# Moving a depthwise convolution from TensorE to GpSimd, and the expert weight loads from GpSimd's queue to ScalarE's, in a state-space and mixture-of-experts layer

## The chip, the cores and the metric

One Trainium2 chip; the same program runs on its 8 cores, each on its own sequence of 4096 tokens, with no exchange between them. The metric is the device time of the slowest core in microseconds (us), less is better. PE is TensorE, PEld its weight load, DVE VectorE, ACT ScalarE, POOL GpSimd, SP SyncE.

## The reference

One layer: out = x + ssm(xn) + moe(xn), with xn the layer norm of x (4096 x 1024 per core). Cut to what matters:

```python
zxbcdt = u @ in_proj_w.T
z, xBC, dt_raw = zxbcdt[..., :2048], zxbcdt[..., 2048:2048 + 2304], zxbcdt[..., -64:]
xBC = conv_general_dilated(xBC.transpose(0, 2, 1), conv_w, (1,), [(3, 3)],
                           feature_group_count=2304)        # depthwise, 7 taps
xBC = silu((xBC + conv_b[None, :, None]).transpose(0, 2, 1))
x, BC = xBC[..., :2048], xBC[..., 2048:]
y = ssd(...)            # forward and backward scan, 32 heads of 64, state 64
skip = x * repeat(x @ fc_D_w.T + D_param, 64)
y = rms_norm(y_fw + y_bw + skip) * norm_w * silu(z)
ssm = y @ out_proj_w.T
# moe: 8 experts, top 2 by the gate; every expert is computed on every token
h = relu(einsum('td,ehd->eth', xn, W1) + b1)                # 1024 -> 2048
moe = einsum('eto,te->to', einsum('eth,eoh->eto', h, W2) + b2, comb)
```

The convolution works on 2304 channels: each output is the sum of 7 products along time, with weights of its own per channel.

## The kernel before

**Stages.** At the start POOL's DMAs cast all weights from f32 in the inputs to bf16 in scratch memory (lines 348 to 353). The first part of the kernel then goes over 32 tiles of 128 tokens, the second (tile_b and tile_c, lines 1080 to 1318) goes over the tiles backwards for the backward scan, the norm, the gate and the output projection. The change touches only the first part and the constants it uses.

**A tile of the first part.** tile_head(i) (line 401) takes tile i through the layer norm, its transposes and the expert gate, and then through the input projection in 9 groups of columns (line 538), whose weights come in by SP as sb_win, one load per group. The channels of xBC end with channels on partitions in sb_asm, as 18 blocks of 128 channels x 134 positions: 128 tokens and 3 neighbours on either side. The neighbours on the right come from the next tile, so the copies at lines 607 and 610 complete tile i-1's blocks only when tile i's projection is over. conv_ssd(i-1) (line 618) follows: convolution, silu, transposes, the step sizes, and for both directions d of the scan four quarters q of 8 heads each.

**The convolution.** For each of the 18 blocks, each of four groups of 32 channels and each of 7 taps, one matmul of a 32x32 diagonal matrix of weights (sb_cdw, from the host's convd) by the block shifted by k accumulates in a bank of pbig (line 628); ACT's silu takes the bank to sb_xifm (blocks 0 to 15, line 637) or sb_bcfm (16 and 17, line 644). Transposes at 657 and 678 and the product with fcdw at 697 read the results.

**The MoE.** ffn(st) (line 986) computes the experts for a stage of four tiles (512 tokens). It is a generator of steps. Per expert: two halves of w1, each one load of 2 MB to sb_wA (line 1014) and 4 steps of 16 matmuls 128x512 (line 1024) with relus on ACT (line 1030); then two halves of w2, each one load of 2 MB (line 1043) and 4 steps of 16 matmuls (line 1053), accumulated by DVE (line 1061). sb_wA has two buffers; a load waits until the last matmul on its buffer, two halves before, is done.

**What sets the order.** The program is recorded by Bld (line 26) as one list of operations, and each engine gets its own in the order of recording, with semaphore waits ahead; there is no scheduler. tile_head and conv_ssd yield numbers, and the loop at line 1335 lets ffn take that many steps at each yield: 2 and 9 in a tile's head, then 21 in conv_ssd (1 after each of the two waves of transposes, 1 before the scan, 1 at the start of each direction, 2 in each quarter). The convolution's own yields give 0. A stage's ffn runs between the four tiles of the next stage; the first four tiles have none, and the last stage's ffn runs alone.

POOL's queue in the first part holds nothing but the weight loads; ACT's holds the activations and one load of sb_xt per tile.

Of the kernel before, what the change touches and what calls it, by code (L numbers as in the profile page):

```python
# [170 lines left out]
def build(nt):  # L171
# [446 lines left out]
    def conv_ssd(c):  # L618
# [4 lines left out]
        for ch in range(18):  # L623
            bank = "b%d" % (ch % 4)
            mm = None
            for bb in range(4):
                for k in range(7):
                    mm = b.t(lambda e, ch=ch, k=k, bb=bb, ar=ar: e.matmul(  # L628
                        pbig[32 * bb:32 * bb + 32,
                             (ch % 4) * 512:(ch % 4) * 512 + 128],  # L630
                        sb["cdw"][32 * bb:32 * bb + 32, ch, k, :],
                        sb["asm"][ar, 32 * bb:32 * bb + 32, ch, k:k + 128],
                        start=(k == 0), stop=(k == 6),
                        tile_position=(32 * bb, 32 * bb)),
                        waits=asm_ok + (bw(bank) if (k == 0 and bb == 0) else []))
            if ch < 16:
                ev = b.s(lambda e, ch=ch, rr=rr: e.activation(
                    sb["xifm"][rr, :, ch, :],
                    pbig[:, (ch % 4) * 512:(ch % 4) * 512 + 128], AF.Silu,
                    bias=sb["cbc"][:, ch:ch + 1]),  # L640
                    waits=[mm, sget(("xifm_free", rr))])
                S[("xifm_ch", rr, ch)] = ev
            else:
                ev = b.s(lambda e, ch=ch, rr=rr: e.activation(
                    sb["bcfm"][rr, :, ch - 16, :],
                    pbig[:, (ch % 4) * 512:(ch % 4) * 512 + 128], AF.Silu,
                    bias=sb["cbc"][:, ch:ch + 1]),
                    waits=[mm, sget(("bcfm_free", rr))])
                S[("bcfm_ch", rr, ch - 16)] = ev
# [788 lines left out]
```

How the kernel before makes its waits and increments, by code:

```python
        def run(eng):  # L83
            waited = {}
            for e, fn, waits, inc, incn in self.ops:
                if e != engname:
                    continue
                for s, v in waits:
                    if waited.get(s, 0) < v:
                        eng.wait_ge(self.handles[s], v)
                        waited[s] = v
                ins = fn(eng)
                if inc is not None:
                    ins.then_inc(self.handles[inc], incn)
```

## Time and profile before

| | |
|---|---|
| median of 2 timed runs | 10118.24 us (10001.32 to 10235.17) |
| the profiled execution, its own time | 9978.68 us |
| its span, slowest core | 9977.1 us (cores 9950.3 to 9977.1) |
| PE busy | 6687.1 us, 67% |
| PEld busy | 3720.8 us, 37% |
| DVE busy | 3452.1 us, 35% |
| ACT busy | 2138.2 us, 21% |
| POOL busy | 501.6 us, 5% |
| mean granted TensorE clock | 0.815 |

The span runs from the first to the last instruction of the slowest core. Busy time of PE counts pipelined matmuls and isn't the same as PE at its peak. The first 800 us are the weight casts, the tiles of the first part end near 8000 us, the last stage's MoE near 8430, and the rest is the second part. Lines named here and below are those of the kernel before; in the changed kernel the ones behind the convolution are 7 higher.

### The profile page before, as it was taken

Reading aid. Unit: us, or ns where it says so; the run is one execution under the profiler, and the core shown is the slowest. Engines: PE = TensorE matmul, PEld = TensorE weight load, DVE = VectorE, ACT = ScalarE, POOL = GpSimd, SP = SyncE. Lnnn points to the kernel's source line nnn. Section 1 sums busy time; section 2 is a strip of 40 time slices with the busy share of each in tenths; the row PEclk is TensorE's granted clock in tenths of the full one; section 3 lists DMA queues with packets and bytes.
Section 4 is the critical chain, followed back from the end, with each engine's and each line's share of the span. In section 5 each row is a group of like instructions: output and inputs, shape, how many; then the busy total and the mean of one; then the engine's idle time right before and its main releaser. Section 6 shows DMA issues by size and latency. Waiting matters only on the chain.

```text
span 9977.1 us, 138956 instructions; the slowest of 8 cores (9950.3 to 9977.1 us)
## 1 busy us (share of the span) xinstructions
PE 6687.1 (67%) x52856; PEld 3720.8 (37%) x52856; DVE 3452.1 (35%) x6659; ACT 2138.2 (21%) x5086; POOL 501.6 (5%) x412
## 2 busy tenths in 40 slices
PE   0004568887787888788878887887888698433343
PEld 0003434444444445444444444444444443111111
DVE  0003343333333333333433333333333411444444
ACT  0001112222222222222222222222222211222222
POOL 0000000000000000000000000000000000111111
PEclk9995568888888888888888888888888799666666
DMA  9993223333343443333333333433443244222221
GB/s 112 111 117 106 86 84 122 126 126 118 131 132 119 141 130 125 121 119 125 126 117 120 126 126 121 132 129 121 135 136 121 70 137 163 75 77 85 77 75 66
DMA packets 568396, 1143.21 MB, mean 115 GB/s; under 512 B 39289, under 2 KB 387833, under 8 KB 565202
## 3 DMA queue, kind: packets, MB, share of 16 engines
q0 software_dynamic: 141632, 623.23, 23.2%
q1 hardware_dynamic: 412290, 460.76, 15.0%
q10 hardware_dynamic: 13824, 50.34, 1.5%
q8 instruction: 435, 7.13, 0.3%
q14 instruction: 215, 1.76, 0.1%
HBM read 1113.03 MB, written 183.64 MB: 130 GB/s over the span
## 4 chain that ended last, share of the span: by engine, by line
PE 60%; DVE 11%; DMA 9%; another core or an unknown queue 7%; ACT 6%; issue 5%; POOL 2%; ACTq 0%; DVEq 0%; SPq 0%; POOLq 0%
PE pbig L1024 16%; PE pyd L1053 11%; PE pyo L1053 9%; DMA sb_win<-win_b 7%; PE pbig L628 7%; PE pbig L575 2%; PE pbig L549 2%; PE pyd L1295 2%; DVE sb_acc L1061 1%; PE pbig L811 1%; ACT sb_mall L829 1%; PE pyo L1295 1%; PE pmed L485 1%; PE pbig L817 1%
## 5 line engine op out<-in xcount | busy, mean ns | idle before, releaser
L1024 PE MATMUL pbig<-sb_xnfm,sb_wA 128*128 128x512 bf16 x8192 | 1942.3, 395 | 128.2 <-ACT sb_mall L829 52.5
L1024 PEld LDWEIGHTS pbig<-sb_xnfm,sb_wA 128*128 128x128 bf16 x8192 | 811.4, 101 | 1156.0 <-issue 316.3
L1030 ACT ACTIVATE sb_hb<-pbig,sb_b1cc 128x512 bf16<-128x512 f32 x1024 | 703.7, 687 | 2247.1 <-PE pbig L1024 2061.2
L1053 PE MATMUL pyd<-sb_wA,sb_hb 128*128 128x512 bf16 x4096 | 1080.7, 424 | 10.4 <-DVE sb_expdtm L777 10.4
L1053 PE MATMUL pyo<-sb_wA,sb_hb 128*128 128x512 bf16 x4096 | 962.5, 390 | 0.0
L829 ACT ACTIVATE sb_mall<-pbig,sb_naltm 128x128 bf16<-128x128 f32 x2048 | 557.3, 383 | 1522.5 <-PE pbig L811 1207.8
L628 PE MATMUL pbig<-sb_asm,sb_cdw 32*32 32x128 bf16 x16128 | 653.1, 276 | 82.9 <-issue 55.8
L628 PEld LDWEIGHTS pbig<-sb_asm,sb_cdw 32*32 32x32 bf16 x16128 | 640.1, 119 | 91.7 <-issue 91.7
L1053 PEld LDWEIGHTS pyd<-sb_wA,sb_hb 128*128 128x128 bf16 x4096 | 432.4, 107 | 598.4 <-issue 226.4
L1053 PEld LDWEIGHTS pyo<-sb_wA,sb_hb 128*128 128x128 bf16 x4096 | 401.5, 101 | 481.1 <-issue 47.1
L463 PE MATMUL pyd<-sb_idf,sb_xnt 128*128 128x128 f32 x128 | 57.2, 447 | 763.7 <-DVE sb_xnt L447 700.6
L549 PE MATMUL pbig<-sb_win,sb_xnfm 128*128 128x512 bf16 x1024 | 273.5, 416 | 341.8 <-DMA sb_win<-win_b 310.8
L840 DVE COPY_PREDICATED_SCALAR sb_mall<-sb_mskz,sb_zc 128x512 bf16 x512 | 358.9, 744 | 411.6 <-ACT sb_mall L829 404.8
L575 PE MATMUL pbig<-sb_xnfm,sb_win 128*128 128x128 bf16 x4608 | 341.5, 239 | 175.3 <-DMA sb_win<-win_b 149.4
L582 DVE CAST sb_asm<-pbig 128x128 bf16<-128x128 f32 x576 | 169.4, 295 | 827.5 <-PE pbig L575 816.3
L1061 DVE SCALAR_TENSOR_TENSOR sb_acc<-pyd,sb_comb,sb_acc 128x512 bf16<-128x512 f32 x256 | 192.0, 750 | 749.7 <-PE pyd L1053 641.3
L575 PEld LDWEIGHTS pbig<-sb_xnfm,sb_win 128*128 128x128 bf16 x4608 | 315.0, 108 | 231.9 <-issue 212.8
L558 DVE CAST sb_zt<-pbig 128x512 bf16<-128x512 f32 x128 | 88.5, 692 | 838.9 <-PE pbig L549 831.8
L1061 DVE SCALAR_TENSOR_TENSOR sb_acc<-pyo,sb_comb,sb_acc 128x512 bf16<-128x512 f32 x256 | 191.9, 750 | 443.1 <-PE pyo L1053 283.6
L1043 POOL DMA_DIRECT2D sb_wA<-w_b x128 | 147.2, 1150 | 3895.4 <-PE pbig L575 2133.1
L463 PEld LDWEIGHTS pyd<-sb_idf,sb_xnt 128*128 128x128 f32 x128 | 23.3, 182 | 805.9 <-issue 805.9
L846 DVE TENSOR_TENSOR sb_mall<-sb_mall,pmed 128x1024 bf16<-128x1024 bf16 x256 | 312.7, 1222 | 30.1 <-PE pbig L1024 4.8
(210 smaller groups left out, 6740.8 us busy)
## 6 DMA issues: line engine op xcount, KB each, us to landing
sb_wA<-w_b POOLq DMA_DIRECT2D x256, 2048.0 KB, 10.1
sb_win<-win_b SPq DMA_DIRECT2D x256, 1024.0 KB, 7.6
w_b<-w1T POOLq DMA_DIRECT2D x8, 4096.0 KB, 306.3
w_b<-w2T POOLq DMA_DIRECT2D x8, 4096.0 KB, 305.8
sb_xt<-u ACTq DMA_DIRECT2D x64, 512.0 KB, 3.3
sb_win<-win_b SPq DMA_DIRECT2D x32, 640.0 KB, 5.3
z_sp<-sb_zt SPq DMA_DIRECT2D x128, 128.0 KB, 3.0
xi_sp<-sb_xitm SPq DMA_DIRECT2D x32, 512.0 KB, 2.6
```

The lines of the kernel that those rows point to most:

```text
L549: mm = b.t(lambda e, kc=kc, g=g, pp=pp, it=it: e.matmul(pbig[:, (g % 4) * 512:(g % 4) * 512 + 512], sb["xnfm"][stb, :, kc, it * CK:(it + 1 ...
L575: ch_abs=ch_abs: e.matmul(pbig[:, (ch_abs % 4) * 512:(ch_abs % 4) * 512 + 128], sb["win"][pp, :, kc, sub * 128:sub * 128 + 128], sb["xnfm" ...
L582: ev = b.v(lambda e, ar=ar, ch_abs=ch_abs: e.tensor_copy(sb["asm"][ar, :, ch_abs, 3:131], pbig[:, (ch_abs % 4) * 512:(ch_abs % 4) * 512 + ...
L628: mm = b.t(lambda e, ch=ch, k=k, bb=bb, ar=ar: e.matmul(pbig[32 * bb:32 * bb + 32, (ch % 4) * 512:(ch % 4) * 512 + 128], sb["cdw"][32 * bb ...
L829: e.activation(sb["mall"][:, pair * 1024 + h8 * 128: pair * 1024 + h8 * 128 + 128], pbig[:, cb + h8 * 128:cb + h8 * 128 + 128], AF.Exp, bi ...
L840: mzt = b.v(lambda e, d=d, mq=mq, pair=pair: e.copy_predicated(sb["mall"][:, pair * 1024 + mq * 512: pair * 1024 + mq * 512 + 512], sb["ms ...
L846: mg = b.v(lambda e, pair=pair: e.tensor_tensor(r3(sb["mall"][:, pair * 1024:pair * 1024 + 1024], 128), r3(sb["mall"][:, pair * 1024:pair ...
L1024: mm = b.t(lambda e, kc=kc, pp=pp, hcl=hcl, TT=TT: e.matmul(pbig[:, (hcl % 4) * 512:(hcl % 4) * 512 + TT], sb["wA"][pp, :, kc, hcl * 128:( ...
L1030: hv = b.s(lambda e, hc=hc, ei=ei, hcl=hcl, TT=TT: e.activation(sb["hb"][:, hc, 0:TT], pbig[:, (hcl % 4) * 512:(hcl % 4) * 512 + TT], AF.Relu,
L1053: mm = b.t(lambda e, kc=kc, pp=pp, tb=tb, pt=pt: e.matmul(pt[:, 0:512], sb["hb"][:, kc, tb * 128:(tb + 1) * 128], sb["wA"][pp].rearrange(" ...
L1061: e.scalar_tensor_tensor(sb["acc"][:, tb, chh * 512:(chh + 1) * 512], pt[:, 0:512], sb["comb"][stb, :, tb, ei:ei + 1], sb["acc"][:, tb, ch ...
L1295: mm = b.t(lambda e, kc=kc, chh=chh, rb=rb, pt=pt: e.matmul(pt[:, 0:512], sb["actf"][rb][:, kc, :], sb["woutv"][:, kc, chh * 512:(chh + 1) ...
```

## The change

Two parts.

First, the convolution leaves PE. POOL computes it from the same sb_asm blocks, in four groups of blocks: 16 and 17, 0 to 5, 6 to 11, 12 to 15. In each group it multiplies the blocks by tap 0 into the accumulator sb_cva (f32), and for each further tap it multiplies into sb_cvt and adds sb_cvt to sb_cva: 13 instructions of 256, 768, 768 and 512 elements per partition. Each waits for the one before it. ACT's silus read sb_cva instead of pbig. There is one accumulator, so a group's first product waits for the silus of the group before. sb_cva, sb_cvt and the weights sb_wpool (the host's wpool, 7 numbers per channel) lie in the memory of sb_cdw.

Second, the loads of sb_wA for w1 and w2 are issued from ACT's queue (dscal) and no longer from POOL's (dgp), at the same places of the recording.

```diff
-    tok_cdw = b.dgp(lambda e: e.dma_start(sb["cdw"][:], dr["convd"]))
+    tok_cdw = b.dgp(lambda e: e.dma_start(sb["wpool"], dr["wpool"]))
...
-        for ch in range(18):
-            bank = "b%d" % (ch % 4)
-            mm = None
-            for bb in range(4):
-                for k in range(7):
-                    mm = b.t(lambda e, ch=ch, k=k, bb=bb, ar=ar: e.matmul(
...
-            if ch < 16:
-                ev = b.s(lambda e, ch=ch, rr=rr: e.activation(
-                    sb["xifm"][rr, :, ch, :],
-                    pbig[:, (ch % 4) * 512:(ch % 4) * 512 + 128], AF.Silu,
...
+        at = None
+        prev_evs = []
+        for (ch0, ch1) in ((16, 18), (0, 6), (6, 12), (12, 16)):
+            nch = ch1 - ch0
+            pw = asm_ok + prev_evs + ([at] if at is not None else [])
+            at = b.g(lambda e, ch0=ch0, nch=nch, ar=ar: e.tensor_tensor(
+                sb["cva"][:, 0:nch, :],
+                sb["asm"][ar][:, ch0:ch0 + nch, 0:128],
+                sb["wpool"][:, ch0:ch0 + nch, 0:1]
+                .broadcast_to([128, nch, 128]), ALU.mult), waits=pw)
+            for k in range(1, 7):
+                tk = b.g(lambda e, ch0=ch0, nch=nch, k=k, ar=ar: e.tensor_tensor(
+                    sb["cvt"][:, 0:nch, :],
+                    sb["asm"][ar][:, ch0:ch0 + nch, k:k + 128],
+                    sb["wpool"][:, ch0:ch0 + nch, k:k + 1]
+                    .broadcast_to([128, nch, 128]), ALU.mult),
+                    waits=pw + [at])
+                at = b.g(lambda e, nch=nch: e.tensor_tensor(
+                    sb["cva"][:, 0:nch, :], sb["cva"][:, 0:nch, :],
+                    sb["cvt"][:, 0:nch, :], ALU.add), waits=[tk, at])
+            prev_evs = []
+            for j in range(nch):
...
+                    ev = b.s(lambda e, ch=ch, j=j, rr=rr: e.activation(
+                        sb["xifm"][rr, :, ch, :], sb["cva"][:, j, :], AF.Silu,
...
+            yield 0
+        S[("asm_free", ar)] = at
...
-                wtok = b.dgp(lambda e, ei=ei, hf=hf, pp=pp: e.dma_start(
+                wtok = b.dscal(lambda e, ei=ei, hf=hf, pp=pp: e.dma_start(
...
-                w2tok = b.dgp(lambda e, ei=ei, chh=chh, pp=pp: e.dma_start(
+                w2tok = b.dscal(lambda e, ei=ei, chh=chh, pp=pp: e.dma_start(
```

PE, end of a tile's head and start of conv_ssd, in a tile with MoE steps. Before:

```order
L575 MATMUL pbig<-sb_xnfm,sb_win 128x128 x16
L590 MATMUL pbig<-sb_win,sb_xnfm 128x64 x8
L628 MATMUL pbig<-sb_asm,sb_cdw 32x128 x504
L657 MATMUL ptb<-sb_idb,sb_bcfm 128x128 x2
L678 MATMUL ptb<-sb_idb,sb_xifm 128x128 x8
L1053 MATMUL pyd<-sb_wA,sb_hb 128x512 x16
```

The same place now:

```order
L575 MATMUL pbig<-sb_xnfm,sb_win 128x128 x16
L590 MATMUL pbig<-sb_win,sb_xnfm 128x64 x8
L664 MATMUL ptb<-sb_idb,sb_bcfm 128x128 x2
L685 MATMUL ptb<-sb_idb,sb_xifm 128x128 x8
L1060 MATMUL pyd<-sb_wA,sb_hb 128x512 x16
```

The 504 matmuls are gone and nothing has come in their place: behind the head stand the transposes of the convolution's result.

ACT, from the gate (lines 513 and 515) to direction 1 of the scan, in a tile with MoE steps. Before (sb_hb: the relus; sb_mall: the scan's exponentials):

```order
L515 ACTIVATE sb_gsc<-sb_gsc 128x1
L1030 ACTIVATE sb_hb<-pbig,sb_b1cc 128x512 x16
L637 ACTIVATE sb_xifm<-pbig,sb_cbc 128x128 x16
L644 ACTIVATE sb_bcfm<-pbig,sb_cbc 128x128 x2
L712 ACTIVATE sb_dts<-sb_dscr 128x64
...
L829 ACTIVATE sb_mall<-pbig,sb_naltm 128x128 x24
L1030 ACTIVATE sb_hb<-pbig,sb_b1cc 128x512 x4
L829 ACTIVATE sb_mall<-pbig,sb_naltm 128x128 x8
L1030 ACTIVATE sb_hb<-pbig,sb_b1cc 128x512 x6
```

The same stretch now, its first part up to the convolution's silus and the load behind them:

```order
L515 ACTIVATE sb_gsc<-sb_gsc 128x1
L1021 DMA sb_wA<-w_b 128x8x1024
L1037 ACTIVATE sb_hb<-pbig,sb_b1cc 128x512 x8
L1021 DMA sb_wA<-w_b 128x8x1024
L1037 ACTIVATE sb_hb<-pbig,sb_b1cc 128x512 x8
L653 ACTIVATE sb_bcfm<-sb_cdw,sb_cbc 128x128 x2
L647 ACTIVATE sb_xifm<-sb_cdw,sb_cbc 128x128 x16
L1050 DMA sb_wA<-w_b 128x16x512
```

and the rest of the tile:

```order
L836 ACTIVATE sb_mall<-pbig,sb_naltm 128x128 x8
L1050 DMA sb_wA<-w_b 128x16x512
L836 ACTIVATE sb_mall<-pbig,sb_naltm 128x128 x16
L1021 DMA sb_wA<-w_b 128x8x1024
L1037 ACTIVATE sb_hb<-pbig,sb_b1cc 128x512 x4
L836 ACTIVATE sb_mall<-pbig,sb_naltm 128x128 x8
L1037 ACTIVATE sb_hb<-pbig,sb_b1cc 128x512 x4
L1021 DMA sb_wA<-w_b 128x8x1024
...
L1037 ACTIVATE sb_hb<-pbig,sb_b1cc 128x512 x2
L1050 DMA sb_wA<-w_b 128x16x512
L836 ACTIVATE sb_mall<-pbig,sb_naltm 128x128 x16
L1050 DMA sb_wA<-w_b 128x16x512
```

Eight loads per tile now stand among ACT's relus, exponentials and silus (1021: w1, 1050: w2), each behind the activations recorded before it.

## Rows read from the trace of the kernel before

**Rows 1.** The spans and mean granted TensorE clocks of the cores; the slowest.
```profile
core 7: 9977.1 us, clock 0.815
```

**Rows 2.** Timeline, PE, one tile: start us, us, line, xcount [idle before <-releaser].
```profile
3031.47 0.40 PE L590 MATMUL pbig<-sb_win,sb_xnfm 128*128 128x64 bf16 x8
...
3032.71 7.45 PE L628 MATMUL pbig<-sb_asm,sb_cdw 32*32 32x128 bf16 x230 [0.84 <-DVE sb_asm L610]
...
3056.21 4.68 PE L1053 MATMUL pyd<-sb_wA,sb_hb 128*128 128x512 bf16 x16
```

**Rows 3.** Timeline, ACT, the silus of that tile's convolution.
```profile
3034.05 1.28 ACT L637 ACT_TABLE_LOAD   x1 [2.53 <-PE pbig L628]
3035.35 1.00 ACT L637 ACTIVATE sb_xifm<-pbig,sb_cbc 128x128 bf16<-128x128 f32 x3
...
3054.02 0.37 ACT L644 ACTIVATE sb_bcfm<-pbig,sb_cbc 128x128 bf16<-128x128 f32 x1 [0.78 <-PE pbig L628]
```

**Rows 4.** Groups of POOL by shape: xcount | busy us, mean ns | idle before.
```profile
L1117 POOL TENSOR_TENSOR sb_stA<-sb_stA,sb_csbt 64x640 f32<-64x640 f32 x31 | 78.1, 2519 | 6.6 <-POOL sb_stA L1108 6.6
...
L1306 POOL TENSOR_TENSOR sb_xmt<-sb_xmt,sb_xnf 128x512 f32<-128x512 f32 x16 | 18.4, 1151 | 593.3 <-DVE sb_drb L1083 556.2 <-DVE sb_xmt L1300 37.1
```

**Rows 5.** POOL's product of line 1223: duration ns min/median/max.
```profile
L1223 POOL TENSOR_TENSOR sb_win<-sb_asm,sb_fcd x32: 1247/1247/2693, 8460.8 to 9934.1; 128x640 bf16<-128x640 bf16 x32
```

**Rows 6.** Timeline, DVE, same tile: its first instruction after the convolution.
```profile
3054.90 0.36 DVE L662 COPY sb_bct<-ptb 128x128 bf16<-128x128 bf16 x2 [22.34 <-PE ptb L657]
```

**Rows 7.** Timeline, POOL, same tile: two issues of weight loads (sb_wA).
```profile
3031.35 1.16 POOL L1043 DMA_DIRECT2D sb_wA<-w_b  x1 [23.88 <-PE pbig L575]
...
3084.16 0.88 POOL L1014 DMA_DIRECT2D sb_wA<-w_b  x1 [51.66 <-PE pbig L817]
```

**Rows 8.** Landing of the w1 loads, issued at line 1014.
```profile
DMA to landing us min/median/max: 8.4/9.0/65.2
```

**Rows 9.** Landing of the w2 loads, issued at line 1043.
```profile
DMA to landing us min/median/max: 9.4/10.4/14.8
```

**Rows 10.** DMA issues, 900 to 1350 us, no sb_wA load in flight; last: us to landing.
```profile
sb_win<-win_b SPq DMA_DIRECT2D x17, 1024.0 KB, 7.1
```

**Rows 11.** Timeline, ACT, same tile: what stands last before four loads' places.
```profile
3005.64 0.69 ACT L1030 ACTIVATE sb_hb<-pbig,sb_b1cc 128x512 bf16<-128x512 f32 x1 [1.04 <-PE pbig L575]
...
3084.21 2.18 ACT L829 ACTIVATE sb_mall<-pbig,sb_naltm 128x128 bf16<-128x128 f32 x8 [10.55 <-PE pbig L811]
...
3153.18 0.69 ACT L1030 ACTIVATE sb_hb<-pbig,sb_b1cc 128x512 bf16<-128x512 f32 x1 [1.04 <-PE pbig L1024]
...
3169.49 1.41 ACT L829 ACTIVATE sb_mall<-pbig,sb_naltm 128x128 bf16<-128x128 f32 x5
```

**Rows 12.** Timeline, PE, same tile: the first matmuls on those four loads.
```profile
3007.17 3.62 PE L1024 MATMUL pbig<-sb_xnfm,sb_wA 128*128 128x512 bf16 x16
...
3084.49 3.63 PE L1053 MATMUL pyd<-sb_wA,sb_hb 128*128 128x512 bf16 x16
...
3152.91 3.62 PE L1053 MATMUL pyd<-sb_wA,sb_hb 128*128 128x512 bf16 x16
...
3172.47 3.62 PE L1053 MATMUL pyd<-sb_wA,sb_hb 128*128 128x512 bf16 x16
```

**Rows 13.** Who PE waited for: us in total, times, longest.
```profile
PE pbig L549 <- DMA sb_win<-win_b: 310.8, 25, 239.1
...
PE pbig L575 <- DMA sb_win<-win_b: 149.4, 54, 5.7
```

**Rows 14.** Timeline, PE, same tile: 16 matmuls after waits on DVE and ACT.
```profile
3073.72 6.12 PE L1053 MATMUL pyd<-sb_wA,sb_hb 128*128 128x512 bf16 x16 [0.37 <-DVE sb_expdtm L777]
```

**Rows 15.** 3060 to 3080 us: busy of PE, PEld, DVE, ACT, POOL; clock; DMA.
```profile
3060.00:3080.00 20.00, 12.64 (x67) 5.54 (x65) 5.98 (x27) 2.92 (x7) 0.00 (x0) 0.74 0.07 28
```

**Rows 16.** Timeline, PE, the last stage's MoE alone.
```profile
8053.79 27.79 PE L1024 MATMUL pbig<-sb_xnfm,sb_wA 128*128 128x512 bf16 x128
...
8081.42 3.62 PE L1053 MATMUL pyd<-sb_wA,sb_hb 128*128 128x512 bf16 x16
```

More of the change, by code:

```diff
@@ L132, in host_prep @@
     cw = inputs["L0_attn_conv_w"][:, 0, :][BCPERM]
-    cd = np.zeros((128, 18, 7, 32), np.float32)
-    cwr = cw.reshape(18, 4, 32, 7)
-    for bb in range(4):
-        for j in range(32):
-            cd[32 * bb + j, :, :, j] = cwr[:, bb, j, :]
-    A["convd"] = cd
+    A["wpool"] = np.ascontiguousarray(cw.reshape(18, 128, 7).transpose(1, 0, 2))
     A["convb"] = np.ascontiguousarray(
@@ L184, in build @@
     for name, shape, dt in [
-        ("winT", (D, DIP), F32), ("convd", (128, 18, 7, 32), F32),
+        ("winT", (D, DIP), F32), ("wpool", (128, 18, 7), F32),
         ("convb", (128, 18), F32), ("dtb", (128, 64), F32), ("alog", (64, 1), F32),
@@ L321, in build @@
     sb["nwb"] = cdwf[:, 0:2048]
+    sb["wpool"] = cdwf[:, 3906:4032].rearrange("p (a k) -> p a k", k=7)
+    sb["cva"] = cdwf[:, 0:1536].bitcast(F32).rearrange(
+        "p (a k) -> p a k", k=128)
+    sb["cvt"] = cdwf[:, 1536:3072].bitcast(F32).rearrange(
+        "p (a k) -> p a k", k=128)
     pbig = nc.alloc_psum_tensor("pbig", [128, 2048], F32)
@@ L622, in conv_ssd @@
         ev = None
-        for ch in range(18):
-            bank = "b%d" % (ch % 4)
-            mm = None
-            for bb in range(4):
-                for k in range(7):
-                    mm = b.t(lambda e, ch=ch, k=k, bb=bb, ar=ar: e.matmul(
[L629 to L635, printed above, removed]
-            if ch < 16:
-                ev = b.s(lambda e, ch=ch, rr=rr: e.activation(
-                    sb["xifm"][rr, :, ch, :],
-                    pbig[:, (ch % 4) * 512:(ch % 4) * 512 + 128], AF.Silu,
[L640 to L649, printed above, removed]
-            bset(bank, ev)
-            if ch % 3 == 2:
-                yield 0
@@ L653, in conv_ssd @@
-        S[("asm_free", ar)] = ev
+        at = None
[20 more added lines that the diff above has]
+            for j in range(nch):
+                ch = ch0 + j
+                if ch < 16:
+                    ev = b.s(lambda e, ch=ch, j=j, rr=rr: e.activation(
+                        sb["xifm"][rr, :, ch, :], sb["cva"][:, j, :], AF.Silu,
+                        bias=sb["cbc"][:, ch:ch + 1]),
+                        waits=[at, sget(("xifm_free", rr))])
+                    S[("xifm_ch", rr, ch)] = ev
+                else:
+                    ev = b.s(lambda e, ch=ch, j=j, rr=rr: e.activation(
+                        sb["bcfm"][rr, :, ch - 16, :], sb["cva"][:, j, :], AF.Silu,
+                        bias=sb["cbc"][:, ch:ch + 1]),
+                        waits=[at, sget(("bcfm_free", rr))])
+                    S[("bcfm_ch", rr, ch - 16)] = ev
+                prev_evs.append(ev)
+            yield 0
```

## The prediction

> **What bounds the kernel now.** Read first the spans of the cores: the slowest takes 9977.1 us [rows 1]; the profiled execution's own time, 9978.68 us, is 1.6 us more, and both lie 1.4% under the median of the two timed runs (10118.24 us). I sum against 9978.7. Then the timeline of PE over one tile of the first part: PE goes from one matmul group to the next with gaps of a microsecond or less, and its order is written out by hand, so that whatever stands at PE's head and isn't ready stops everything behind it. The convolution is one piece of that row: 504 small matmuls, the first at 3032.71 us, right behind the last group of the tile's head at 3031.47, and 0.84 us after the DVE copy that completes its input [rows 2]. ACT's silus follow at its pace and end at 3054.39 (3054.02 + 0.37) [rows 3]; PE's next MoE matmuls start at 3056.21 [rows 2]. So the convolution holds PE for 21.7 us per tile. There are 32 tiles; 28 of them carry 32 MoE steps each between their own instructions, eight weight loads of 2 MB among them; four have none, and the last stage's MoE (eight experts) runs alone afterwards.
>
> **Term 1: the convolution on POOL.** POOL needs the same completed input, so it can't start earlier than PE did, and between the head and the MoE step PE has only the transposes of the result. The new wait is therefore POOL's whole time. Per tile there are 18 blocks of 128 columns, 2304 elements per partition; 7 products and 6 sums make 16128 and 13824 elements. Neither form occurs before, but near ones do. POOL's sum in f32 takes 1151 ns for 512 elements, 2.25 ns each [rows 4]; its bf16 product with a broadcast operand 1247 ns for 640, 1.95 ns each [rows 5]. That gives 31.1 + 31.4 = 62.5 us. Each instruction waits for the one before it; the pair on sb_stA that does so loses 6.6 us in 31 cases, 0.21 us each [rows 4]; 48 such handovers inside the four groups make 10.2. Between groups POOL waits for ACT, because all groups use one accumulator: 18 silus at 0.33 us (three in 1.00) are 6.0 us, the first pays a table load of 1.28 [rows 3], and seven changes of engine at 0.21 make 1.5. Sum 81.5 us against 21.7: plus 59.8 per tile. Bounds: 1.95 ns for everything and no handovers, 58.3 + 8.8 = 67 us; the rate of the f32 sum on sb_stA (2519 ns for 640 elements, 3.94 ns each [rows 4]), 118 + 19 = 137 us. I take the middle rows and not the slow one, since that one runs beside DVE instructions of the same kind, while DVE does nothing during the convolution: it idles 22.34 us before the copy behind it [rows 6].
>
> The Trainium skill has this as a rule (SBUF — State Buffer, "Who interferes with whom"): VectorE and GpSimd share one port pair under an exclusive lock, and a VectorE instruction with two SBUF inputs keeps GpSimd's reads out. Line 1223's product, 1247 ns at its minimum and 2693 at its maximum, agrees [rows 5]. By that rule the slow rate would hold wherever DVE works beside POOL, and here it doesn't.
>
> **Term 2: the weight loads on ACT's queue.** Before, POOL had nothing else to do and issued a load as soon as its buffer was free: at 3031.35 the one that PE first uses at 3056.21, at 3084.16 one used at 3109.93 [rows 7]. That lead of about 25 us hid a landing of 9.0 us for w1 [rows 8] and 10.4 for w2 [rows 9]. On ACT a load stands behind every activation recorded before it, and those depend on matmuls just ahead of the ones that want the load. What the landing costs on this queue isn't shown: the nearest row on a hardware queue is 1 MB of sb_win in 1 KB pieces, 7.1 us with no weight load in flight [rows 10]. The w1 loads have as many pieces (1024, of 2 KB), so I keep 9.0; the w2 loads have twice as many (2048 of 1 KB), so I take the middle of 10.4 and 2 x 7.1 = 14.2, which is 12.3. Bounds 8.4 and 14.2 for both.
>
> The stall of a load is: end of the last activation before it, plus landing, minus the time at which PE starts on it now [rows 11, 12]:
> w1 second half, in the head: 3006.33 + 9.0 - 3007.17 = 8.2.
> w2 second half, quarter 0: 3086.39 + 12.3 - 3084.49 = 14.2.
> w2 first half, direction 1, quarter 1: 3153.87 + 12.3 - 3152.91 = 13.3.
> w2 second half, quarter 3: 3170.90 + 12.3 - 3172.47 = 10.7.
> Three more, read in the same way: w1 first half in the head 3.3 (behind the gate's exponentials; a mean, since it is 3.9 in three tiles of four and less in the stage's first), w1 first half in quarter 2 9.9, w1 second half before direction 1 7.7. The eighth, w2 first half, stands behind all 18 silus. It is issued when the convolution is over, and PE starts on it 12.3 us after the last silu where it now takes 1.8 (3056.21 - 3054.39): plus 10.5.
> Sum per tile 67.3 + 10.5 = 77.8 us. A part takes the place of waits for sb_win: 149.4 + (310.8 - 239.1) = 221 us in all [rows 13], 7 per tile, of which I count 5 as absorbed.
>
> In the last stage, where only MoE runs, w2's second half and the next w1's first half are issued early (no activation stands between), but w1's second half and w2's first half stand behind a relu (0.69): 9.7 + 13.0 per expert.
>
> The Trainium skill says that the issuing engine doesn't matter for the transfer (DMA: Bandwidth & Descriptors, "Issuing engines are not separate DMA queues"): all run on the same 16 engines, and another issuer saves only issue time. By that rule w2 would land in 10.4 as before, four times 1.9 less per tile and eight times in the last stage, and the time would be about 14,360. No run here shows yet which holds; the row of sb_win speaks for a slower landing.
>
> **Term 3: TensorE's clock.** After waits in which PE did little, 16 matmuls that take 3.62 us in the steady parts [rows 12] take 6.12 [rows 14]; the stretch around them has a mean granted clock of 0.74 [rows 15], a mix of the levels 2.4 and 1.2 GHz. So a block behind a long wait costs up to 2.5 us more. Seven of the eight waits are long; one block after the convolution already pays 1.06 (4.68 against 3.62 [rows 2, 12]). 7 x 2.5 - 1.1 = 16.4; I take 16 (bounds 0 and 22).
>
> **Sum.** Per tile with MoE: 59.8 + 77.8 - 5 + 16 = 148.6; x 28 = 4161. The four tiles without MoE: 59.8 less 3 for transposes that now run during the wait, 57 x 4 = 228. Last stage, where both kinds of matmul run with no gap now (128 in 27.79 us, then 16 in 3.62 [rows 16]): 8 x (9.7 + 13.0 + 2 x 2.5) = 222. Together 4611, and 9978.7 + 4611 = 14,590 us. The rest is costed at nothing: the smaller constant at the start hides behind the weight casts, and the second part of the kernel isn't touched. The PE work that goes buys nothing, as PE waits in its place.
>
> **Rivals.**
> *The loads on ACT land slower, by the number of pieces:* 14.2 us for w1 too. For it: [rows 10]. Against it: the software queue moves the same ones in 9.0 [rows 8]. 28 x (4 x 5.2 + 4 x 1.9) + 8 x 7.1 = 852 more: 15,440.
> *POOL runs at the contended rate,* 3.94 ns: 55.5 more on each of 32 tiles: 16,370. For it: that row exists [rows 4], and shifted reads may be slow in a way that no row shows. Against: idle DVE [rows 6].
> *The loads stay hidden,* ACT being far enough ahead, and only the convolution costs: 28 x (59.8 - 1.5 + 1.4) + 228 = 1900: 11,880. Against it: three of the loads stand behind a relu of the very matmuls that precede them on PE [rows 11, 12].
> *Faster:* POOL's convolution overlaps PE's other work, and PE gets its 21.7 us back in each of 32 tiles: 9978.7 - 694 = 9,285. It decides at the point where POOL's time falls under 21.7 us or PE has other steps to run meanwhile. Against it: 0.72 ns per element would be needed, and the order leaves PE no step between the head and the transposes.
>
> **How the numbers follow.** The forecast 0.72, slow landing 0.10, contended POOL 0.11, hidden loads 0.05, faster 0.02. The forecast's own range: with half the clock loss, w2 at 10.4 and fewer handovers on POOL, some 23 us per tile less, 13,950; the other way 19 more, 15,130. Slow landing is taken in with its own spread: 13,800 to 15,800. Slower by over 2% (about what a measurement of this kernel can tell from no change) 0.97, same 0.01, faster 0.02.
>
> **What would show it.** Right: POOL busy around 32 x 62.5 = 2000 us more; per tile some 80 us from the convolution's first product to its last silu, in which PE does only transposes; PE's waits for sb_wA near 10 us, about eight per tile, issued behind a relu or an exponential on ACT; a lower mean granted clock. Wrong: products of 768 elements far from 1.5 us, or waits for sb_wA under 3 us; then the term in question falls by its own amount.

## The result, and the profile after

| | before | changed |
|---|---|---|
| median | 10220.7 us (10 runs, 9995.76 to 10457.07) | 13757.7 us (11 runs, 13655.86 to 13878.01) |
| profiled execution, its own time | 9978.68 | 13661.91 |
| mean granted clock of the slowest core | 0.815 | 0.733 |

The changed kernel is slower: ratio 1.3707, 95% interval 1.3634 to 1.3779. The forecast was 14,590 with a range of 13,800 to 15,800. The direction was right, but the forecast was 832 us above the median and 928 above the profiled execution; the median lies 42 us under the range's low end. The sum had 4611 us in it, and the two profiled executions differ by 3683. A run here is sometimes disturbed on one die or both (a lower clock there and a longer span); numbers below are of undisturbed dies, and the core is named.

The page of the changed kernel: busy times, part of its queues, and the chain that ended last.

```profile
PE 6386.3 (47%) x36728; PEld 3128.1 (23%) x36728; DVE 3450.3 (25%) x6659; ACT 2111.5 (15%) x5086; POOL 2345.8 (17%) x1820
...
q10 hardware_dynamic: 411136, 587.23, 12.8%
...
PE 41%; DMA 17%; POOL 17%; DVE 7%; ACT 6%; issue 5%; another core or an unknown queue 5%; ACTq 0%; POOLq 0%; DVEq 0%; SPq 0%
```

No engine is over half busy. POOL, which stood in 2% of the chain, now stands in 17%, and so do DMAs. Who PE waited for (total us, times, longest):

```profile
PE ptb L685 <- ACT sb_xifm L647: 1558.5, 68, 23.7
PE pyd L1060 <- DMA sb_wA<-w_b: 1460.7, 120, 27.2
PE pbig L1031 <- DMA sb_wA<-w_b: 872.3, 120, 12.6
...
PE ptb L664 <- ACT sb_bcfm L653: 418.9, 32, 13.4
PE pbig L549 <- DMA sb_win<-win_b: 281.6, 15, 246.3
```

The first four were no waits of any size before. The convolution gives the first and the fourth; the loads give the second and the third, 240 waits, of which 28, one per tile, stand behind the convolution and are mostly its own (below). The waits for sb_win shrank from 310.8 to 281.6 (its long first one included) and at line 575 from 149.4 to 55.3 [rows 13].

One tile on PE's timeline (start us, us, line, what, [idle before <- releaser]) answers to [rows 2, 12, 14]:

```profile
5067.32 6.14 PE L1031 MATMUL pbig<-sb_xnfm,sb_wA 128*128 128x512 bf16 x16 [9.40 <-DMA sb_wA<-w_b]
...
5105.52 0.56 PE L664 MATMUL ptb<-sb_idb,sb_bcfm 128*128 128x128 bf16 x2 [13.04 <-ACT sb_bcfm L653]
5129.47 1.61 PE L685 MATMUL ptb<-sb_idb,sb_xifm 128*128 128x128 bf16 x6 [23.40 <-ACT sb_xifm L647]
5154.36 0.56 PE L685 MATMUL ptb<-sb_idb,sb_xifm 128*128 128x128 bf16 x2 [23.28 <-ACT sb_xifm L647]
5181.05 5.60 PE L1060 MATMUL pyd<-sb_wA,sb_hb 128*128 128x512 bf16 x16 [26.14 <-DMA sb_wA<-w_b]
...
5217.74 6.03 PE L1060 MATMUL pyd<-sb_wA,sb_hb 128*128 128x512 bf16 x16 [8.68 <-DMA sb_wA<-w_b]
...
5251.26 9.79 PE L1031 MATMUL pbig<-sb_xnfm,sb_wA 128*128 128x512 bf16 x32 [8.61 <-DMA sb_wA<-w_b]
...
5313.38 6.00 PE L1060 MATMUL pyd<-sb_wA,sb_hb 128*128 128x512 bf16 x16 [8.71 <-DMA sb_wA<-w_b]
...
5341.08 5.80 PE L1060 MATMUL pyd<-sb_wA,sb_hb 128*128 128x512 bf16 x16 [5.61 <-DMA sb_wA<-w_b]
```

Between 5092 and 5181 PE does 10 transposes and nothing else. The wait of 26.14 is put down to the load because the load came last, but 19 of it is POOL's last group of blocks. Every later load has its own wait of 5.6 to 8.7 us, and the first 16 matmuls behind most of them take about 6 us instead of 3.6.

POOL by shape (count | busy us, mean ns | idle before) answers to [rows 4]:

```profile
L640 POOL TENSOR_TENSOR sb_cdw<-sb_cdw 128x768 f32<-128x768 f32 x384 | 690.7, 1799 | 55.1
L634 POOL TENSOR_TENSOR sb_cdw<-sb_asm,sb_cdw 128x768 f32<-128x768 bf16 x384 | 566.8, 1476 | 55.1
```

and the landing of the loads issued at line 1021 (w1) and line 1050 (w2), min/median/max, to [rows 8, 9]:

```profile
DMA to landing us min/median/max: 7.6/8.3/14.6
DMA to landing us min/median/max: 8.1/8.3/15.2
```

ACT's timeline (ACTq: its issues) shows when a load goes out, against [rows 11]:

```profile
5056.23 0.69 ACT L1037 ACTIVATE sb_hb<-pbig,sb_b1cc 128x512 bf16<-128x512 f32 x1 [1.04 <-PE pbig L575]
5056.31 0.37 ACTq L1021 DMA_DIRECT2D sb_wA<-w_b  x1
...
5172.56 0.40 ACT L647 ACTIVATE sb_xifm<-sb_cdw,sb_cbc 128x128 bf16<-128x128 f32 x1 [16.89 <-POOL sb_cdw L640]
5172.72 0.37 ACTq L1050 DMA_DIRECT2D sb_wA<-w_b  x1
5172.87 0.97 ACT L647 ACTIVATE sb_xifm<-sb_cdw,sb_cbc 128x128 bf16<-128x128 f32 x3
...
5209.32 0.37 ACTq L1050 DMA_DIRECT2D sb_wA<-w_b  x1
5209.48 1.41 ACT L836 ACTIVATE sb_mall<-pbig,sb_naltm 128x128 bf16<-128x128 f32 x5
```

The load follows the activations ahead of it in ACT's queue, but it goes out as soon as the last of them is under way or queued: 0.61 us before the relu's end (5056.92), 1.57 before the exponentials' (5210.89).

### The profile page after: what moved, and what is told of

Same layout as the page of the kernel before. It is cut to its first block, busy times and chain, and to the rows that moved or that the text cites. A ratio compares the mean times of both kernels' runs of the same rounds, so it can differ in the third digit from the quotient of the medians.

```text
span 13660.4 us, 109834 instructions; the slowest of 8 cores (13624.1 to 13660.4 us)
## 1 busy us (share of the span) xinstructions
PE 6386.3 (47%) x36728; PEld 3128.1 (23%) x36728; DVE 3450.3 (25%) x6659; ACT 2111.5 (15%) x5086; POOL 2345.8 (17%) x1820
## 3 DMA queue, kind: packets, MB, share of 16 engines
q10 hardware_dynamic: 411136, 587.23, 12.8%
q8 instruction: 309, 5.06, 0.2%
## 4 chain that ended last, share of the span: by engine, by line
PE 41%; DMA 17%; POOL 17%; DVE 7%; ACT 6%; issue 5%; another core or an unknown queue 5%; ACTq 0%; POOLq 0%; DVEq 0%; SPq 0%
DMA sb_wA<-w_b 15%; PE pbig L1031 15%; PE pyd L1060 9%; POOL sb_cdw L640 8%; POOL sb_cdw L634 7%; PE pyo L1060 5%; PE pbig L575 1%; PE pyd L1302 1%; PE pbig L549 1%; POOL sb_cdw L628 1%; DMA sb_win<-win_b 1%; ACT sb_mall L836 1%; DVE sb_acc L1068 1%; ACT sb_xifm L647 1%
## 5 line engine op out<-in xcount | busy, mean ns | idle before, releaser
L1031 PE MATMUL pbig<-sb_xnfm,sb_wA 128*128 128x512 bf16 x8192 | 2124.1, 422 | 937.5 <-DMA sb_wA<-w_b 872.3
L1060 PE MATMUL pyd<-sb_wA,sb_hb 128*128 128x512 bf16 x4096 | 1231.9, 468 | 1471.0 <-DMA sb_wA<-w_b 1460.7
L628 POOL TENSOR_TENSOR sb_cdw<-sb_asm,sb_cdw 128x768 f32<-128x768 bf16 (+2 forms) x128 | 147.6, 1153 | 8413.0 <-DVE sb_asm L610 8012.3
L1031 PEld LDWEIGHTS pbig<-sb_xnfm,sb_wA 128*128 128x128 bf16 x8192 | 851.9, 106 | 2111.0 <-issue 1377.6
L640 POOL TENSOR_TENSOR sb_cdw<-sb_cdw 128x768 f32<-128x768 f32 (+2 forms) x768 | 1071.2, 1395 | 110.1
L634 POOL TENSOR_TENSOR sb_cdw<-sb_asm,sb_cdw 128x768 f32<-128x768 bf16 (+2 forms) x768 | 885.2, 1153 | 110.1
L685 PE MATMUL ptb<-sb_idb,sb_xifm 128*128 128x128 bf16 x512 | 89.2, 245 | 1568.7 <-ACT sb_xifm L647 1558.5
L1060 PEld LDWEIGHTS pyo<-sb_wA,sb_hb 128*128 128x128 bf16 x4096 | 403.6, 101 | 488.1 <-issue 59.7
L690 DVE COPY sb_xitm<-ptb 128x128 bf16<-128x128 bf16 x512 | 72.9, 216 | 1624.5 <-PE ptb L685 1551.7
L647 ACT ACTIVATE sb_xifm<-sb_cdw,sb_cbc 128x128 bf16<-128x128 f32 x512 | 159.9, 388 | 2022.8 <-POOL sb_cdw L640 2022.8
L685 PEld LDWEIGHTS ptb<-sb_idb,sb_xifm 128*128 128x128 bf16 x512 | 45.0, 102 | 1617.3 <-issue 1608.0
L549 PE MATMUL pbig<-sb_win,sb_xnfm 128*128 128x512 bf16 x1024 | 267.1, 409 | 309.6 <-DMA sb_win<-win_b 281.6
L575 PE MATMUL pbig<-sb_xnfm,sb_win 128*128 128x128 bf16 x4608 | 310.4, 226 | 82.6 <-DMA sb_win<-win_b 55.3
```

Source lines behind the costliest of these rows:

```text
L549: mm = b.t(lambda e, kc=kc, g=g, pp=pp, it=it: e.matmul(pbig[:, (g % 4) * 512:(g % 4) * 512 + 512], sb["xnfm"][stb, :, kc, it * CK:(it + 1 ...
L575: ch_abs=ch_abs: e.matmul(pbig[:, (ch_abs % 4) * 512:(ch_abs % 4) * 512 + 128], sb["win"][pp, :, kc, sub * 128:sub * 128 + 128], sb["xnfm" ...
L634: tk = b.g(lambda e, ch0=ch0, nch=nch, k=k, ar=ar: e.tensor_tensor(sb["cvt"][:, 0:nch, :], sb["asm"][ar][:, ch0:ch0 + nch, k:k + 128], sb[ ...
L640: at = b.g(lambda e, nch=nch: e.tensor_tensor(sb["cva"][:, 0:nch, :], sb["cva"][:, 0:nch, :], sb["cvt"][:, 0:nch, :], ALU.add), waits=[tk, ...
L647: ev = b.s(lambda e, ch=ch, j=j, rr=rr: e.activation(sb["xifm"][rr, :, ch, :], sb["cva"][:, j, :], AF.Silu, bias=sb["cbc"][:, ch:ch + 1]), ...
L1031: mm = b.t(lambda e, kc=kc, pp=pp, hcl=hcl, TT=TT: e.matmul(pbig[:, (hcl % 4) * 512:(hcl % 4) * 512 + TT], sb["wA"][pp, :, kc, hcl * 128:( ...
```

## The experiments

"Before" in differences is the profiled execution of the kernel before, 9978.7.

**1. The convolution alone.** The changed kernel, with its loads back on POOL's queue.

```diff
-                wtok = b.dscal(lambda e, ei=ei, hf=hf, pp=pp: e.dma_start(
+                wtok = b.dgp(lambda e, ei=ei, hf=hf, pp=pp: e.dma_start(
```

(and w2tok alike.)

> The convolution on POOL as in the change, the weight loads back on POOL's queue. Theory A (two separate costs: the convolution's wait on PE and the late loads): the loads that aren't recorded behind the convolution are early again, only w2's first half, issued behind POOL's last sum, is late. Per tile with MoE 59.5 for the convolution, 7 for that load, 2 to 3 for the clock, x 28, plus 4 x 57: a span near 12,150 us (11,950 to 12,350). PE's waits for sb_wA are then only those behind the convolution. Theory B (the loads cost nothing of their own, the whole loss is the convolution's): it stays within 2% of the changed kernel's 13,660. Theory C (POOL's queue is blocked by the convolution so that most loads are late there too): over 13,000.

Measured: profiled 11964.5 us, the lowest of 4 (median 12399.8). PE's waits, core 7:

```profile
PE ptb L685 <- ACT sb_xifm L647: 1561.3, 68, 23.7
PE pyd L1060 <- DMA sb_wA<-w_b: 784.9, 28, 30.9
```

The convolution alone costs 1986 us, some 190 less than I expected of it. The waits for loads are 28 instead of 240: one per tile, behind the convolution, since POOL issues that load only when its own convolution is done. Line 1031 waits for no load. On POOL's queue the loads land in 9.4 (w1) and 10.6 us (w2), about as before (9.0 and 10.4), though the DMA engines move little more than in the changed kernel (95 GB/s over the span against 83): idle engines don't make the 8.3 us.

**2. The loads alone.** The kernel before, with its two loads on dscal.

> The convolution stays on PE as before; only the eight weight loads per tile go to ACT's queue. Theory A: seven waits of PE for sb_wA of 4 to 10 us, 51 us per tile, 5.5 behind the convolution's silus, 10 for TensorE's clock, less 9 absorbed, 57 x 28, plus 167 in the last stage: a span near 11,750 us (11,500 to 12,000). Theory B (loads on ACT cost nothing of their own): 9977 within 1%. It also tells the landing: 8.3 us on this queue with the convolution on PE, if the queue makes it; back near 10 if the changed kernel's idle time makes it.

Measured: die 0 at 11736.8 to 11765.6 (the run 12055.1, through its other die; lowest run 11914.8, median 12093.8 of 6). Core 1:

```profile
PE pyd L1053 <- DMA sb_wA<-w_b: 909.8, 120, 9.3
PE pbig L1024 <- DMA sb_wA<-w_b: 867.5, 120, 11.8
```

240 waits, 7.4 us each: all that the move of the queue does is done without the convolution. It costs 1799 us on that core (11765.6 against 9966.5), as expected. The landings are 8.3 (w1) and 8.4 us (w2), with PE's convolution in place. Together the two parts cost 3785 one by one and 3683 at once, so they barely share a cost.

**3. The loads ahead.** The changed kernel with every load recorded one half earlier (before the matmuls of the preceding half), still on ACT.

```diff
+        issue(0)
...
-                wtok = b.dscal(lambda e, ei=ei, hf=hf, pp=pp: e.dma_start(
...
+                issue(4 * ei + hf + 1)
+                wtok = wtoks[4 * ei + hf]
```

> The changed kernel, but each weight load is recorded on ACT's queue one half earlier, at the start of the half before, when its buffer has just become free. Theory A (the loads are late because of their place behind activations, not because of the queue): PE's waits for sb_wA vanish, also behind the convolution; what stays is the convolution, 58 to 60 per tile x 28 plus 4 x 57: a span near 11,890 us (11,750 to 12,100), some 250 under the kernel with the loads on POOL. Theory D (ACT's queue or its landing is the cost): over 13,000, with waits for sb_wA as in the changed kernel.

Measured: die 1 at 11586.3 to 11612.1, lowest run 11616.1 (median 12092.3 of 6). Core 5:

```profile
PE ptb L685 <- ACT sb_xifm L647: 1911.2, 96, 23.6
...
PE pbig L549 <- DMA sb_win<-win_b: 290.8, 30, 245.2
```

All waits for sb_wA are gone, on the same queue: the cost was the place in ACT's order, and not ACT as issuer. That is 2048 us of span back. The landing alone isn't better here: issued one half earlier, the w2 loads take longer on the same queue (min/median/max), and w1's are at 8.2.

```profile
DMA to landing us min/median/max: 8.1/9.3/19.0
```

So the 8.3 us for w2 hold where PE stands waiting for the load, and not for this queue in general: one half ahead w2 takes 9.3 here, 9.7 in experiment 4 and 8.9 in experiment 5. What else is in flight then wasn't varied. The span came out about 280 under what I expected, and 350 under the run with loads on POOL. Part of that is in its timeline: PE's first MoE block, whose weights are there now, runs beside POOL's last group, and the wait behind it is 12.51 instead of 26.14.

```profile
4190.91 5.61 PE L1075 MATMUL pyd<-sb_wA,sb_hb 128*128 128x512 bf16 x16
4196.36 0.39 PE L685 MATMUL ptb<-sb_idb,sb_xifm 128*128 128x128 bf16 x4
4209.25 1.14 PE L685 MATMUL ptb<-sb_idb,sb_xifm 128*128 128x128 bf16 x4 [12.51 <-ACT sb_xifm L647]
```

**4. The convolution a tile ahead.** As 3, and PE runs the scan of tile i-2 while POOL convolves tile i-1; the silus are recorded in four places of the scan.

```diff
-                for h_ in conv_ssd(i - 1):
-                    fg = pump(fg, h_)
+                cv = conv(i - 1)
+                for h_ in ssd(i - 2, cv):
+                    fg = pump(fg, h_)
+                drain(cv)
```

> As with the loads one half earlier, and the convolution of tile i-1 on POOL runs beside the scan of tile i-2 on PE, whose order is put one tile later; the silus are recorded in four places among the scan's exponentials; three buffers for sb_dtr. Theory A (POOL's 81 us cost only because PE had nothing else in its row): they vanish and PE also saves the 21.7 us of its own convolution per tile; six more table loads of 1.28 us on ACT give some back: a span of 9,300 to 9,650 us, faster than before. Theory E (POOL and DVE hold each other up when they run together, by the shared port): POOL's sums of 768 elements take clearly over 1.80 us and DVE's instructions with two inputs in SBUF are longer; the gain is eaten up, 9,900 or more.

Measured: die 0 at 9521.3 to 9564.0, lowest run 9559.9 (median 9895.7 of 6), as expected. The same kernel again, for an interval:

> The same kernel as the overlapped convolution again, for an interval: 9,560 us in undisturbed runs, 4 to 5% under the kernel before.

Measured: median 9855.1 of 7 against 10221.7 of 11 for the kernel before; ratio 0.9687, interval 0.9591 to 0.9784, under the 4 to 5% that I expected. It rests on two runs of this kernel (9661.0 and 9769.0), too few to hold the gain for certainly over 2%. Those two have granted clocks of 0.785 to 0.810 on die 0, where the lowest run of experiment 4 has 0.822 to 0.825, so the ratio may understate the gain: lowest against lowest there, 9559.9 and 10003.7, is 4.4%. What made POOL's convolution expensive was its place on the path. How much moving it gains is told by experiment 5, which has the same loads and the convolution on PE: 9820.7 there and 9559.9 here, 261 us or 8 per tile, and not PE's whole 21.7. It also shows POOL beside a working DVE; by shape, core 1:

```profile
L640 POOL TENSOR_TENSOR sb_cdw<-sb_cdw 128x768 f32<-128x768 f32 x384 | 716.7, 1866 | 55.1
L634 POOL TENSOR_TENSOR sb_cdw<-sb_asm,sb_cdw 128x768 f32<-128x768 bf16 x384 | 599.2, 1560 | 55.0
```

and that core's busy times:

```profile
PE 6066.4 (64%) x36728; PEld 3077.5 (32%) x36728; DVE 3771.2 (39%) x6659; ACT 2345.2 (25%) x5272; POOL 2425.3 (25%) x1820
```

Sums 4% slower (1799 before), products 6% (1476), and DVE busy 321 us more. These averages hide a sharp cost on DVE's side. Its instructions with two inputs in SBUF carry nearly all of the 321 us: sb_bhat's products 166, those on sb_stA 72, sb_xall's 54. Durations of sb_bhat's products in ns, min/median/max, in the changed kernel (core 5) and here (core 1):

```profile
L866 DVE TENSOR_TENSOR sb_bhat<-sb_bct,sb_expdtm x256: 682/685/687, 949.0 to 11494.6; 128x512 bf16<-128x512 bf16 x128
L873 DVE TENSOR_TENSOR sb_bhat<-sb_bct,sb_expdtm x256: 681/686/2301, 1032.2 to 7555.3; 128x512 bf16<-128x512 bf16 x128
```

Of the 256 here, the 130 that run while POOL works take 1966 ns in the mean, and the other 126 take 684. So theory E's sign is there, and only its price (9,900 or more) isn't. The rival of a contended POOL (3.94 ns per element) would still have been wrong with both at work: 1866 ns for 768 is 2.43.

**5. PE's convolution, loads ahead on ACT.** The kernel before with the issue of experiment 3 alone, to see what the queue itself is worth.

> Convolution on PE as before, the weight loads on ACT's queue, recorded one half earlier. Theory A: the place behind activations is the whole cost of the loads, so this is the kernel before again, 9977 us within 1%, waits for sb_wA near zero; and the 4 to 5% of the overlapped convolution come from the convolution alone. Theory D (ACT's queue costs of its own): 10,200 or more. Theory F (the earlier loads are a gain of their own): under 9,800.

Measured: 9820.7 profiled, 9820.74 the lowest of 4, spans 9768.9 to 9819.2: 158 under the kernel before, which no theory had. PE's waits are those of before, within 10 us each, but for one on sb_acc (83.1 to 58.6) and those inside the convolution. What differs most is PE's own convolution, in the row of line 628 (below): 101 of the 158 us, busy and idle together. In the kernel before, a 2 MB load goes out at 3031.35 [rows 7], about a microsecond before the convolution's 504 matmuls, and here none is in flight then. Two runs cross the two conditions.

**6. A load beside PE's convolution, on ACT's queue.** As 5, with w2's second half recorded ahead of the silus.

```diff
+        if S.get('nxt') is not None:
+            S['hook'](S['nxt'])
+            S['nxt'] = None
         asm_ok = [S[("asm_ready", c)], S[("asm_left", c)], tok_cdw, tok_cbc]
```

> The kernel before with the loads one half ahead on ACT's queue, as in the run of that name, but the load of w2's second half is recorded just ahead of the convolution's silus, so that it is in flight beside PE's convolution, where the kernel before has it from POOL's queue (issue at 3031.35, one microsecond ahead of the convolution). In the kernel before the convolution's matmuls take 653.1 us with 82.9 us of idle time, in the run with no load beside them 603.3 and 31.4. Theory Q (POOL's queue is what slows the convolution): here 603 and 31 again, 9,820 us. Theory L (any load in flight beside it slows it): here about 650 and 80, 9,920 us.

**7. No load beside it, on POOL's queue.** The kernel before, with one more wait.

```diff
-                    waits=[sget(("wA_free", pp)), cv_w2[ei]])
+                    waits=[sget(("wA_free", pp)), cv_w2[ei]]
+                    + ([S["conv_last"]] if chh == 1 else []))
```

> The kernel before, all loads on POOL's queue, but the load of w2's second half also waits for the convolution's last silu, so that nothing is in flight beside the convolution; PE uses it 30 us later, three times its landing. Theory Q and theory L alike: the convolution's matmuls near 603 us with 31 of idle time (653.1 and 82.9 before), the time 9,980 - 100 = 9,880 us. Theory T (the convolution is slower for another reason, such as loads from POOL's queue at other places, and the load beside it is innocent): 650 and 80, 9,980 us.

The convolution's row among PE's groups (count | busy, mean ns | idle before). The kernel before, POOL's queue and a load beside it, core 7:

```profile
L628 PE MATMUL pbig<-sb_asm,sb_cdw 32*32 32x128 bf16 x16128 | 653.1, 276 | 82.9 <-issue 55.8 <-DVE sb_asm L610 26.0 <-DVE sb_asm L1350 1.1
```

Experiment 6, ACT's queue and a load beside it, core 2:

```profile
L631 PE MATMUL pbig<-sb_asm,sb_cdw 32*32 32x128 bf16 x16128 | 640.1, 271 | 77.6 <-issue 53.5 <-DVE sb_asm L610 23.1 <-DVE sb_asm L1376 1.1
```

Experiment 5, ACT's queue and none beside it, core 0:

```profile
L628 PE MATMUL pbig<-sb_asm,sb_cdw 32*32 32x128 bf16 x16128 | 603.3, 250 | 31.4 <-DVE sb_asm L610 23.1 <-issue 7.0 <-DVE sb_asm L1365 1.1
```

Experiment 7, POOL's queue and none beside it, core 7:

```profile
L628 PE MATMUL pbig<-sb_asm,sb_cdw 32*32 32x128 bf16 x16128 | 587.5, 247 | 27.2 <-DVE sb_asm L610 22.6 <-issue 3.5 <-DVE sb_asm L1352 1.1
```

Busy and idle together: 736 and 718 us with a load beside it, 635 and 615 without, whichever queue carries it. Theory L holds: a 2 MB load in flight costs the small matmuls 80 to 120 us in all, half of it as idle time for which the trace names no releaser. Times agree in direction: 6 has spans of 9884.5 to 9941.4 (lowest run 9918.3, median 10063.7 of 6), and 7, expected at 9,880, has cores at 9855 to 9930 in its lowest run (9931.4; median 10395.8 of 6). Its profiled execution is one of its longer ones (10318.1, granted clock 0.778 on core 7), so only its row of line 628 is used.

The traces show how the load costs this. In the kernel before, the tile of [rows 2] in three stretches, before, in and behind the pause at 3040.1 (us, busy of PE, PEld, DVE, ACT, POOL; granted clock, DMA share, GB/s):

```profile
3032.70:3040.10 7.40, 7.39 (x230) 7.33 (x231) 0.00 (x0) 3.67 (x8) 0.00 (x0) 1.00 0.84 282
3040.10:3041.60 1.50, 0.06 (x2) 0.00 (x1) 0.00 (x0) 0.45 (x2) 0.00 (x0) 0.90 0.08 22
3041.60:3053.90 12.30, 12.30 (x275) 12.10 (x274) 0.00 (x0) 3.31 (x9) 0.00 (x0) 0.50 0.02 4
```

and a tile of experiment 7, with no load beside it:

```profile
3145.55 16.96 PE L628 MATMUL pbig<-sb_asm,sb_cdw 32*32 32x128 bf16 x504 [0.70 <-DVE sb_asm L610]
```

PE runs at a granted clock of 1.00 (the level of 2.4 GHz), 32 ns per matmul, pauses, and runs on at 0.50 (1.2 GHz), 45 ns per matmul. The clock alone accounts for that rate: in the first tile of the kernel before, at 0.50 throughout, the 504 take 22.2 us with no load and no pause. In experiment 5, 154 of the 256 convolutions of all cores run at 0.97 or more, and in the kernel before none of the 232 with a load in flight. Over all cores a pause of more than 0.5 us stands in 213 of the 232 convolutions of the kernel before that have a load in flight, and in 216 of 224 in experiment 6; without a load it stands in 20 of 256 (experiment 5) and 11 of 248 (experiment 7). Each of these pauses ends 1.1 to 1.8 us after a packet of queue 8 has been moved. The page calls that queue instruction; it moved 7.13 MB before and 5.06 MB in the changed kernel, which has 32,256 instructions fewer on PE and PEld, about 64 bytes for each. So PE seems to wait here for its own instructions, whose packets come late beside the load. That reading fits every pause, but no run varied it alone.

**8. The last stage's MoE beside the last two scans.** As 4, and the last ffn is interleaved with the scans of the last two tiles instead of running alone.

```diff
-            drain(ffn(nst - 1))
...
+        fg = ffn(nst - 1)
+        for h_ in ssd(nt - 2, cv):
+            fg = pump(fg, h_)
```

> The overlapped convolution, and the last stage's MoE steps are put between the instructions of the last two scans instead of behind them. Those two scans run alone now, 100 to 130 us each in which PE is mostly idle; 42 of the 132 steps of 3.6 us fit into them: 100 to 170 us less, a span of 9,380 to 9,460. If PE isn't what waits there, nothing is gained: 9,550.

> The version with the convolution on POOL one tile ahead and the last stage's MoE beside the last two scans, for an interval. Its least time so far is 9,469 us, 91 us under the least of the version without the second edit (9,560). Theory: 9,470 undisturbed, ratio to the kernel before 0.95 to 0.96. Rival: the second edit gains nothing, ratio 0.968 as measured for the version without it.

Measured: lowest 9468.7 in the first run (median 9822.2 of 6) and 9494.1 in the second (median 9875.0 of 8, with 10341.3 of 11 for the kernel before). Die 1 of the second profiled run is at 9419.1 to 9462.5, where die 0 of experiment 4 is at 9521.3 to 9564.0: about 100 us gained, outside either's spread, and at the low end of the 100 to 170 expected (9468.7 where 9,380 to 9,460 stood). The ratio of 0.95 to 0.96 that I expected has no interval: there are too few runs for one.

## Why the prediction came out as it did

**What bounds the kernel: right in substance, with one misreading.** PE's order by hand is what made both waits count. But the load at 3031.35 isn't the one that PE first uses at 3056.21: its buffer was freed at 3030.7, by w1's second half, so it is w2's second half, used at 3084.49. The leads are 50 and 53 us for these two, and not 25; for the four behind them they are 19 to 29. No term used the lead. The same row held something that I passed over: this load runs beside the convolution and slows it (experiments 5 to 7).

**Term 1, the convolution on POOL: right.** From 5092.4, PE's last matmul of the head, to the last silu's end at 5173.84 are 81.4 us; forecast 81.5. Its parts were off both ways: conv instructions busy 2104 us in all, 65.8 per tile, where 62.5 stood; handovers 0.14 us and not 0.21. That the two errors cancel to 0.1 us is luck. The products with f32 output cost 1.92 ns per element and the sums 2.34, near the rows 1.95 and 2.25 taken from [rows 4, 5]. The other half of the argument, that DVE's idleness protects it from the slow rate, hardly matters for POOL: with DVE at work its sums and products were 4 to 6% slower (experiment 4), and not twice. The Trainium skill's rule (SBUF — State Buffer, "Who interferes with whom") is that VectorE and GpSimd share a port pair under an exclusive lock, and that an instruction of VectorE with two SBUF inputs contends with one of GpSimd that reads SBUF. The trace of experiment 4 agrees, but the cost falls mostly on DVE: 1966 ns in the mean for a product that takes 684 without POOL beside it.

**Term 2, the weight loads: the mechanism right, the size wrong, and this is the step that failed.** The step is "the w2 loads have twice as many (2048 of 1 KB), so I take the middle of 10.4 and 2 x 7.1 = 14.2, which is 12.3". Measured: 8.3 for w2, and 8.3 for w1 with half as many pieces. Scaling with pieces from one row of another load was wrong. Four w2 loads per tile at 4.0 us less are 16, four of w1 at 0.7 less are 3; the loads also leave up to 1.6 us before the end of the activations behind which I put them. The seven stalls, mean over the 28 tiles, are 10.2, 8.8, 8.7, 6.5, 8.8, 5.8 and 3.3, 52.1 together where 67.3 stood, and the eighth costs 5.4 instead of 10.5: 20.3 us per tile less, 28 x 20.3 = 570 of the 928 us. Nearly all of it is in the w2 loads; of w1's, the second half in the head waits 2 us more than forecast, and the others make up for it. That all eight loads would wait, each with a landing, was right (experiment 2), and so was the reason, their place behind activations (experiment 3). The rule of the Trainium skill (DMA: Bandwidth & Descriptors, "Issuing engines are not separate DMA queues") would have taken 10.4 and come to 14,360, nearer than I did; but the issuing queue isn't indifferent here either, for w2 lands in 8.3 to 8.4 from ACT's and in 10.4 to 10.6 from POOL's (experiments 1 and 2); with the loads one half ahead on ACT's the difference is smaller, 8.9 to 9.7.

**Term 3, the clock: mechanism right, a third too large.** PE's busy time without the convolution grew from 6687.1 - 653.1 = 6034 to 6386, or 352 us; some 32 of it is in the last stage, and the rest is 11.4 per tile where 16 stood. Most blocks behind waits do cost about 2.4 more (6.00 to 6.14 against 3.62), but in the tile shown the one behind the convolution takes 5.60, another 5.14, and the one that took 6.12 before [rows 14] takes 4.99:

```profile
5199.36 4.99 PE L1060 MATMUL pyd<-sb_wA,sb_hb 128*128 128x512 bf16 x16 [0.37 <-DVE sb_expdtm L784]
...
5284.38 5.14 PE L1031 MATMUL pbig<-sb_xnfm,sb_wA 128*128 128x512 bf16 x16 [6.78 <-DMA sb_wA<-w_b]
```

**The sum, again with measured terms.** Per tile 59.7 + 52.1 + 5.4 + 11.4 = 128.6; the tiles' mean period grew from 233.6 to 352.1, by 118.5. The 10 between them were put at 5 for absorbed waits. Some 4 are waits for sb_win that went (221 to 90.6 us in all), and 3 are the transposes, which run during the wait: I took them off in the four tiles without MoE and forgot them in the other 28. The rest, about 3, I can't place. Tiles without MoE: +58, +52 and +61 against 57. At the start, put at nothing, the first tile's head ends 19 us earlier (792 against 811); which part of the change does that wasn't tested. Last stage +169 against 222: two waits per expert, as forecast. PE's timeline in the last stage:

```profile
11609.51 15.39 PE L1031 MATMUL pbig<-sb_xnfm,sb_wA 128*128 128x512 bf16 x64 [8.14 <-DMA sb_wA<-w_b]
11633.88 6.48 PE L1060 MATMUL pyd<-sb_wA,sb_hb 128*128 128x512 bf16 x16 [8.97 <-DMA sb_wA<-w_b]
```

**The rivals.** Slow landing fell (8.3 and not 14.2), and contended POOL (2.34 ns and not 3.94). The loads don't stay hidden in this order, and do so one half earlier (experiment 3: 11,612, where that rival stood at 11,880). The faster rival, the convolution beside PE's other work, isn't what the change does; once the order gives PE something to do (experiment 4), 419 of its 694 us are gained (9,560 against 9,285). Three waits of PE on DVE are 267 us longer there than before (sb_xnt 792.3 and 700.6, sb_xall 217.5 and 162.2, sb_acc 205.0 and 84.7), which fits DVE's longer instructions; no run separates the two.

**The range.** All three misses lay on one side because I took the slower of two plausible readings each time: pieces, the end of the activation, 2.5 us behind every wait. Beside the 570 us of Term 2 these are 129 of Term 3, 53 of the last stage, 140 of what was absorbed, and the 19 at the start.
